# Moving four pieces of work in a fused attention and feed-forward kernel: the inexact-weights flag, block 0's preparation, the last layer's eighth piece, and the second block's low tokens

### What is the reference?

```python
def attn(x, W_kqv, m):                       # x: 2 x 2048 x 256
    k, q, v = jnp.split(x @ W_kqv, 3, axis=-1)            # then split in 16 heads
    score = jnp.einsum('bqhd,bkhd->bhqk', q, k) / math.sqrt(256) + m * (key - query)
    score = jnp.where(causal, score, -jnp.inf)
    return jnp.einsum('bhqk,bkhd->bqhd', softmax(score), v)

def ffn(x):                                  # _tlin(x, w, s) = (x @ w.T) * s, w ternary
    h = silu(_tlin(x, w1_w, w1_s)) * _tlin(x, w2_w, w2_s)
    h = gelu(_tlin(h, h1_w, h1_s), approximate=False)
    h = gelu(_tlin(h, h2_w, h2_s), approximate=False)
    return _tlin(h, w3_w, w3_s)

x = x + layernorm(attn(layernorm(x), W_kqv, m))
x = x + layernorm(ffn(layernorm(x)))
```

### What does the change do?

The flag moves from step 20 of the seventh group to step 21 of the eighth, and on GpSimd its reduction moves behind the rounding of the first half's weights. The preparation of block 0 moves from step 22 to step 29 of the eighth group. In the projections of block 0, VectorE makes block 1's low tokens ahead of block 2's statistics and normalisation; the other blocks keep their order. In the last layer the first seven pieces of tiles 0 and 1 come first, then the eighth of both, then tiles 2 and 3 whole.

```diff
-PREPARE_STEP = 22
+PREPARE_STEP = 29
-FLAG_STEP = 20
+FLAG_STEP = 21
...
-    if n == GROUPS - 2 and s == FLAG_STEP:
+    if n == GROUPS - 1 and s == FLAG_STEP:
         out.append(("flag", 0, None))
...
                 early(g, 0)
                 early(g, 1)
+                if g == 0:
+                    for c in range(DC):
+                        x_lo(1, c)
                 if g + 2 < BLOCKS:
                     find_stats(g + 2)
...
-                if g + 1 < BLOCKS:
+                if 0 < g < BLOCKS - 1:
                     x_lo(g + 1, 0)
                 early(g, 4)
-                if g + 1 < BLOCKS:
+                if 0 < g < BLOCKS - 1:
                     x_lo(g + 1, 1)
...
             pool.wait_ge(split_done, 4 * (GROUPS - 1))
-            pool.wait_ge(flag_done, 1)
-            nc.gpsimd.partition_all_reduce(env["inexact"][:, :], flag[:, :], P, RMAX).then_inc(inexact_done, 1)
-            pool.wait_ge(inexact_done, 1)
             pool.wait_ge(loaded[(GROUPS - 1) % 2], placed(GROUPS - 1))
             round_weights(nc, pool, env, range(LAYER1_PIECES, FIN_PIECES), raw_in, w_split)
             pool.wait_ge(pv_done, len(STEPS) * (GROUPS - 1))
             round_weights(nc, pool, env, range(LAYER1_PIECES), raw_in, w_split)
+            pool.wait_ge(flag_done, 1)
+            nc.gpsimd.partition_all_reduce(env["inexact"][:, :], flag[:, :], P, RMAX).then_inc(inexact_done, 1)
+            pool.wait_ge(inexact_done, 1)
...
-                for t in range(NT):
-                    pe.wait_ge(y_done, NT * g + t + 1)
-                    n = 0
-                    for c in range(HC):
+                def part(t, first, end):
+                    for c in range(first, end):
                         if t == 0:
                             pe.wait_ge(bl_done, HC * g + c + 3)
-                        for w, a in pairs:
+                        for n, (w, a) in enumerate(pairs):
                             last = nc.tensor.matmul(ps_y[t][:, 0:D], a[:, c, t * P:(t + 1) * P], w[:, c, :],
-                                                    start=(n == 0), stop=(n == len(pairs) * HC - 1))
-                            n += 1
+                                                    start=c == 0 and n == 0, stop=c == HC - 1 and n == len(pairs) - 1)
+                    return last
+
+                for t in range(2):
+                    pe.wait_ge(y_done, NT * g + t + 1)
+                    part(t, 0, HC - 1)
+                for t in range(NT):
+                    if t >= 2:
+                        pe.wait_ge(y_done, NT * g + t + 1)
+                    last = part(t, HC - 1 if t < 2 else 0, HC)
                     last.then_inc(y_ps, 1)
```

### Where does the old version spend its time?

The page is one execution under the profiler, slowest core; times in us unless marked ns, Lnnn a source line. Parts: engine busy times, 40 slices in busy tenths (PEclk is TensorE's granted clock), DMA queues, the critical chain, the costliest instruction groups (busy, mean ns, idle before and its releaser), DMA issues. The chain is left out here.

```text
span 1560.4 us, 26314 instructions
## 1 busy us (share of the span) xinstructions
PE 1522.7 (98%) x9888; PEld 1015.4 (65%) x9888; DVE 1087.1 (70%) x2177; ACT 879.1 (56%) x1155; POOL 382.2 (24%) x267
## 2 busy tenths in 40 slices
PE   6999999999999999999999899999999999999998
PEld 5775555455554555545554378888888888888886
DVE  6879999999999999999998165443334354444443
ACT  4436777767767777677777734444333653333332
POOL 2131754919549190300312010000000000000000
PEclk9999999999999999999999999999999999999999
DMA  6428225061250702307311132112220562222221
GB/s 179 119 77 130 70 43 104 29 111 62 45 101 29 113 33 49 57 2 103 110 42 35 36 122 95 54 54 81 81 81 40 195 250 81 81 81 81 81 81 41
DMA packets 42098, 126.94 MB, mean 81 GB/s; under 512 B 8241, under 2 KB 22449, under 8 KB 35649
## 3 DMA queue, kind: packets, MB, share of 16 engines
q1 hardware_dynamic: 33792, 95.49, 24.2%
q0 software_dynamic: 8208, 30.15, 6.1%
HBM read 69.24 MB, written 30.75 MB: 64 GB/s over the span
## 5 line engine op out<-in xcount | busy, mean ns | idle before, releaser
L325 DVE TENSOR_REDUCE part_max<-ring 128x1 f32<-128x512 f32 (+3 forms) x1280 | 696.4, 604 | 48.4 <-PE ring L305 24.9
L871 ACT ACTIVATE att_probs<-att_ps_s 128x1024 f32<-128x1024 f32 (+3 forms) x640 | 547.8, 898 | 212.4 <-PE att_ps_s L935 110.3
L305 PE MATMUL ring<-att_ks,att_qs 56*128 56x512 f32 (+3 forms) x640 | 214.3, 426 | 1.6 <-DVE part_max L325 1.0
L305 PE MATMUL ring<-wide 56*128 56x512 f32 (+3 forms) x640 | 207.8, 427 | 2.1 <-DMA wide<-kq_early 0.8
L1084 PE MATMUL fin_ps<-fin_hh,h1h 128*128 128x512 f32 x512 | 200.3, 391 | 0.0
L1084 PE MATMUL fin_ps<-fin_hl,h1h 128*128 128x512 f32 x512 | 199.4, 389 | 0.0
L1084 PE MATMUL fout_ps<-ah,wide 128*128 128x512 f32 x512 | 199.2, 389 | 0.0
L1084 PE MATMUL fout_ps<-al,wide 128*128 128x512 f32 x512 | 198.4, 387 | 0.0
L932 PE MATMUL att_ps_s<-wide 58*128 58x512 f32 (+3 forms) x640 | 186.9, 413 | 1.3 <-ACT att_probs L871 0.2
L932 PE MATMUL att_ps_s<-att_qs,att_ks 58*128 58x512 f32 (+3 forms) x640 | 180.4, 416 | 5.6 <-ACT att_probs L871 4.8
L305 PEld LDWEIGHTS ring<-att_ks,att_qs 56*128 56x128 f32 x640 | 103.1, 185 | 94.7 <-DVE part_max L325 85.0
(11 more groups left out here) (156 smaller groups left out, 2382.6 us busy)
## 6 DMA issues: line engine op xcount, KB each, us to landing
h<-fin_ho SPq DMA_DIRECT2D x16, 1024.0 KB, 3.9
att<-h SPq DMA_DIRECT2D x8, 2048.0 KB, 8.8
raw<-in_h POOLq DMA_DIRECT2D x24, 512.0 KB, 4.1
raw<-in_h2w SPq DMA_DIRECT2D x12, 512.0 KB, 4.2
raw<-in_w POOLq DMA_DIRECT2D x10, 512.0 KB, 4.1
xs<-in_x SPq DMA_DIRECT2D x9, 512.0 KB, 4.4
vs<-qkv_vt POOLq DMA_DIRECT2D x8, 544.0 KB, 4.1
att_ks<-xo_xn SPq DMA_DIRECT2D x32, 128.0 KB
```

What stands on the lines that cost most here:

```text
L305: last = nc.tensor.matmul(bank[:, 0:w], env["qs"][n % 2][p][rows, t * P:(t + 1) * P], env["ks"][n % 2][p][rows, c * TB:c * TB + w], start= ...
L325: nc.vector.reduce_max(part_max[:, h, t, c:c + 1], env["ring"][at % RING][:, 0:max_width(t, c)], axis=AX.X).then_inc(env["ring_used"], 1)
L871: nc.scalar.activation(probs[k % P_SLOTS][:, 2 * p:2 * p + 2, skip:TB], ps_s[p][:, :, skip:TB], ACT.Exp).then_inc(exp_done, 1)
```

### What were the times without the change?

| what | before |
|---|---|
| median of 3 runs | 1560.69 us (1557.75 to 1562.83) |
| profiled execution: its own time / its span | 1562.24 us / 1560.4 us |
| mean granted TensorE clock | 0.996 |
| busy: TensorE / VectorE / ScalarE / GpSimd | 1522.7 / 1087.1 / 879.1 / 382.2 us |
| VectorE's flag (two instructions at 752.27 us, in the seventh group) | 1.21 + 0.15 us |
| block 0 prepared on VectorE / its first transpose on TensorE | 848.98 to 859.76 us / 886.4 us |
| last layer, first block: starts of two matmuls in a row / of the last before the wait / of the first after it | 1282.66, 1282.78 / 1283.97 / 1284.76 us |
| projections, second block: starts of two matmuls of the keys in a row, a little later | 29.42, 29.65 us |

### What did the forecast say?

The prediction took TensorE to bound the kernel nearly everywhere, so only its standing time could be won: 4.7 (last layer) + 2 (low tokens) + 0.5 (flag) = 7.2 us, giving 1553.5 us, range 1549.5 to 1557.5.

### What happened to the run time?

Change in run time: -0.54%.

The changed kernel takes 1553.95 us (median of 5 runs, 1550.77 to 1554.22); the kernel before, timed five times in all by then, takes 1562.83 us (1557.75 to 1565.59). The ratio is 0.9946 with a 95% interval of 0.9932 to 0.9961: 0.54% faster, or 8.4 us of 1562.83.

A forecast was written before the change was run, and what follows sets the result against it.

The forecast's parts named there:

- the last layer: Last layer: 14 matmuls fill the wait for the last hidden piece; 0.67 us a block, 4.7 us in seven blocks.
- the low tokens: Projections: second block's low tokens moved ahead of the statistics end TensorE's wait and half clock; 2 us net.
- the flag: Attention: the flag's 1.36 us leave VectorE's dense maxima; VectorE nearly as full as TensorE, so 0.5 us counted.
- The eighth block: Last layer, eighth block: first two results reach VectorE together, its finishing chain is a little late; nothing won.
- new wait: Projections, third block's low tokens: later statistics and normalisation cost about 1 us, perhaps with half clock behind it.
- The preparation: Last attention group: preparing block 0 some steps later still ends well before its transposes; 0 us.

The follow-up runs named there:

- the first four experiments: Against the kernel before (1561.81 us): last layer's order alone 1555.55; only four matmuls ahead 1559.54; flag and preparation alone 1559.20; full change with preparation at step 22 1550.50 us.

### Why was the prediction right?

The forecast was 7.2 us less by the last layer (4.7), the low tokens (2) and the flag (0.5). Measured were 0.54%, some 8.4 us. The direction and the main cause were right; the mechanism behind the flag's term was not. Read from one profile of each kernel, the last layer gave 5.4 us net, the low tokens 1.7 and the flag 2.3, and the end of the last attention group, put at 0, took 1.4 back. So the terms were off by up to 2 us, and the errors partly cancelled: that the total came so near is in part luck. So is the nearness of the forecast time, 1553.5 to 1553.95 us: it was counted from 1560.69 us, and with two more runs the kernel before stood at 1562.83.

**The last layer is the main cause, and a little larger than forecast.** The step was: the wait for the low part of the eighth hidden piece costs 0.67 us a block; 14 matmuls of the second tile fill it; seven blocks gain 4.7 us, the eighth nothing. The last layer now takes 7.55 us in every block, where it took 8.30, with no idle line left, and each block follows the one before it 0.76 us sooner: 6.05 us up to the last matmul. With this order alone the kernel took 1555.55 against 1561.81 us, 5.8 us less: that is most of the 8.4. With only four matmuls ahead of the eighth piece, the gap between the starts before and after the wait shrank from 0.78 to 0.31 us and no further: the gain goes by the work that is moved into the wait. One detail was missed: the matmul after a wait is followed by the next after 0.22 instead of 0.12 us, so a wait costs 0.76 and not 0.67 us. The eighth block was rightly put near nothing: it gains its 0.76 us too, but the finishing chain gives 0.62 back, since the results of the first two tiles now come together. That is read from VectorE's last lines; in the kernel before:

```profile
1547.55 0.43 DVE L1562 TENSOR_TENSOR xo_xn<-fout_ps_y,s_sb 128x256 f32<-128x256 f32 x1 [0.70 <-PE fout_ps_y L1597]
...
1549.36 0.42 DVE L1562 TENSOR_TENSOR xo_xn<-fout_ps_y,s_sb 128x256 f32<-128x256 f32 x1 [0.70 <-PE fout_ps_y L1597]
...
1553.19 0.42 DVE L1562 TENSOR_TENSOR xo_xn<-fout_ps_y,s_sb 128x256 f32<-128x256 f32 x1
...
1555.94 0.43 DVE L1556 TENSOR_TENSOR xo_xn<-xo_xn,xs 128x256 f32<-128x256 f32 x1
```

and in the changed kernel:

```profile
1540.31 0.42 DVE L1565 TENSOR_TENSOR xo_xn<-fout_ps_y,s_sb 128x256 f32<-128x256 f32 x1 [1.61 <-PE fout_ps_y L1598]
...
1541.33 0.39 DVE L1565 TENSOR_TENSOR xo_xn<-fout_ps_y,s_sb 128x256 f32<-128x256 f32 x1
...
1544.91 0.42 DVE L1565 TENSOR_TENSOR xo_xn<-fout_ps_y,s_sb 128x256 f32<-128x256 f32 x1
...
1547.65 0.43 DVE L1559 TENSOR_TENSOR xo_xn<-xo_xn,xs 128x256 f32<-128x256 f32 x1
```

Before, VectorE had 0.70 us to spare ahead of the second tile; now the first two results come together, the second queues behind the first, and VectorE doesn't catch up to the end. The last tile's multiplication starts 0.94 us after TensorE's last matmul starts (1544.91 - 1543.97), where it was 0.31 (1553.19 - 1552.88).

**The low tokens came out near the forecast in the profile, by a partly different way.** The step was: 3.8 us won before the second block's keys (a wait of 2.3 and half clock behind it), about 1 us lost again in a new wait before the third block's, perhaps with half clock behind it, 2 us net. The new wait is 0.92 us, but no half clock follows it. In its place TensorE waits 0.68 us, at 46.66 us, for the transfer of the early keys; all four profiles with the new order have this wait (0.7 to 1.1 us), none of the four with the old. TensorE's lead over the kernel before, 2.5 us at the fourth block's keys, is 1.7 us at the fifth's. VectorE's first row maximum, still in the projections, comes 1.7 us earlier; over all profiles it stands at 59.6 to 60.4 us with the new order and at 62.0 to 62.3 us with the old. In the measured time of the low tokens alone this gain is not shown: 1562.08 against 1561.77 us, ratio 0.9994 (0.9977 to 1.0011).

**The flag was mis-sized, and its mechanism missed.** The step was: VectorE is nearly as full as TensorE, so 1.36 us taken from it count for 0.5 us. The runs show more: TensorE stands still behind the flag, and in most profiles its clock falls after that. In all five profiles with the flag at its old place TensorE waits 1.0 us for the row maxima that VectorE makes behind the flag, and in the three with the flag moved that wait is gone. Take the stretch from the last row maximum before the flag's old place to the second after it. In the one profile where the clock stayed full behind the wait, it took 28.63 us, 0.9 to 1.3 more than the 27.31 to 27.76 us with the flag moved; in the other four half clock followed and it took 30.08 to 31.64 us. From the kernel before to the changed one that made 2.3 us in place of 0.5. In the kernel before, the flag, TensorE's wait and the clock stand in three views. VectorE's timeline:

```profile
752.27 1.21 DVE L896 TENSOR_REDUCE att_exact_min<-kq_early 128x1 f32<-128x1024 f32 x1
753.51 0.15 DVE L898 TENSOR_SCALAR att_flag<-att_exact_min 128x1 f32<-128x1 f32 x1
```

TensorE's timeline:

```profile
753.92 0.50 PE L305 MATMUL ring<-att_ks,att_qs 56*128 56x512 f32 x1 [1.01 <-DVE part_max L325]
```

and the windows (stretch; its length; busy us and instructions of TensorE, weight load, VectorE, ScalarE, GpSimd; granted clock; DMA share; GB/s):

```profile
752.00:756.00 4.00, 2.99 (x25) 1.52 (x24) 3.84 (x9) 1.62 (x2) 1.65 (x3) 0.97 0.02 4
756.00:760.00 4.00, 4.00 (x37) 2.52 (x34) 2.27 (x7) 1.28 (x3) 1.04 (x1) 0.60 0.74 262
856.00:860.00 4.00, 3.17 (x29) 0.94 (x27) 2.22 (x10) 3.98 (x5) 2.42 (x4) 1.00 0.80 255
```

With the last layer's order alone the same wait was there and the clock stayed full (the wait, then the windows):

```profile
753.99 0.50 PE L305 MATMUL ring<-att_ks,att_qs 56*128 56x512 f32 x1 [1.00 <-DVE part_max L325]
...
752.00:756.00 4.00, 3.00 (x26) 1.58 (x24) 3.85 (x9) 1.62 (x2) 1.65 (x3) 1.00 0.02 4
756.00:760.00 4.00, 4.00 (x46) 2.87 (x42) 3.63 (x11) 2.17 (x5) 1.04 (x1) 1.00 0.77 262
```

The changed kernel has full clock where the flag stood, and half clock later, in the last line:

```profile
748.00:752.00 4.00, 4.00 (x43) 2.60 (x44) 3.54 (x9) 2.93 (x4) 2.19 (x3) 1.00 0.67 170
752.00:756.00 4.00, 4.00 (x43) 2.19 (x40) 3.70 (x10) 1.59 (x4) 1.99 (x3) 1.00 0.55 213
...
856.00:860.00 4.00, 4.00 (x20) 1.13 (x17) 0.00 (x0) 2.11 (x3) 0.00 (x0) 0.64 0.00 0
```

**The preparation was put at 0, and the end of the last group lost 1.36 us.** From the last row maximum to the feed-forward net's first matmul the changed kernel took 45.76 us, the kernel before 44.40. The loss is the half clock of the last line above, not a wait for the preparation: up to the fall TensorE does the same work, 4.2 us earlier, and the preparation only begins at 861.31 us. With the preparation put back at its old step the half clock was there again in the one profile, of its slowest run (granted clock 0.69 near 856 us, 45.74 us); with the flag moved and the preparation late, and nothing else changed, it was not (44.41 us). So the late preparation is neither needed for this half clock nor enough for it; its cause stays open. Two of three profiles with the flag moved have it and none of five with the flag at its old place; whether the flag's move makes it likelier is open. It is also open whether the old step is better for the time: the full change with it took 1550.50 us (ratio 0.9923, 0.9906 to 0.9939), an interval that overlaps the full change's.

In measured times the flag's net worth in the full change is not resolved: with flag and preparation put back the ratio was 0.9944 (0.9925 to 0.9964), with them moved 0.9946 (0.9932 to 0.9961), while moving them alone gave 0.9982 (0.9969 to 0.9996).

### What carries over to other kernels?

Where an engine that bounds the kernel waits once per block for the last piece of a sum, order its work so that other sums' ready pieces stand ahead of that piece, as much of them as the gap in the starts is long. Here that would be six matmuls (0.67 us by 0.118, an estimate that no run tested). The 14 that were moved closed the gap, but the finishing chain grew from 3.06 to 3.68 us; with four it stayed at 3.06. Size such a wait by the distance of the starts before and after it, not by the idle time shown (0.50 us shown, 0.76 us gained). And lay one landmark of each stage from two traces side by side: gains and losses of a few tenths of a per cent, which cancel in the total, then separate. A profile is one execution with its own falls of the clock, so a landmark is sure only where several profiles agree.

### What did the runs show of the hardware?

- A wait of 1.0 us on TensorE was followed by half clock in four of five profiles and by full clock in one, at the same place of the same work. The stretch around it took 28.63 us with full clock and 30.08 to 31.64 with half clock, against 27.31 to 27.76 without the wait: the price of the same wait was 1 to 4 us. Near 856 us the granted clock fell to 0.64 in the changed kernel and stayed at 1.00 in the one with flag and preparation moved alone, though TensorE had been busy alike in the three stretches of 4 us before 856 us (3.30, 3.62 and 3.12 us in the first, 3.30, 3.62 and 3.13 in the second, where they lie 2.75 us later; in the first the fall begins in the last of them, at 0.93).
- At 512 columns, matmuls start 0.43 us apart at half clock (granted clock 0.50, 1.2 GHz) and 0.23 us at full clock (1.00, 2.4 GHz). The Trainium skill, "TensorE: Matmul & The Clock Gate", section "Wait — 56ns, not 53.3ns?", gives 426.7 ns and 215.7 ns for the two; the trace agrees at half clock and is some 7% longer at full.
- Between the 1st and the 4th row maximum, three of eight profiles lost 1 to 3 us to half clock near 120 us, in kernels whose work there did not differ from others that lost nothing (107.52 to 109.76 against 106.32 to 106.97 us). Single runs of one kernel differ by more, and the slower ones at a lower mean granted clock: beside the first four experiments the kernel before ran from 1558.62 us, at 0.998, to 1568.80 us, at 0.990.
